# A quantised FFN activation in thirds with integer conversions, and tokenizer global scores from premultiplied key weights

## The edit

In the tokenizer, a new step `gu` multiplies the global key weights by the query and sums each head's 32 columns into 8, stored beside the value weights. `gkv` then multiplies by 264 columns instead of 512 and gives the scores directly. The sum over the four windows in `gsoft norm` is two additions instead of one strided reduction. Two one-element activations (`spare`) are added on ScalarE, one Exp after the last `red root` and one Sqrt after the last `soft exp`. The scheduler counts 0.4 us instead of 0.12 us from the end of a TensorE step to its reader, so that the list comes out in another order.

In the FFN, rounding is done by writing to int32 tensors instead of adding `MAGIC`, in one instruction instead of two (the last rounding, of `o`, stays as it was). The work after the gate product goes in three pieces of 1280 columns instead of two of 1920, with a maximum taken for each piece. Each global maximum is spread to all partitions by one matmul against the identity instead of a transpose and a second matmul. The weight transposes behind the gate product use four PSUM banks instead of two, eight of them stand ahead of the third global maximum and the others ahead of the fourth. The rounded copy of `e_up` and its split move into the gate product's time. `QUANT` and `ROUND` move the rounding of two FFN weight matrices to later copies of the first attention.

```diff
-            at = max([free[key[0]]] + [n if isinstance(n, float) else done[n] + 0.12 if n in done else BIG for n in needs]
+            at = max([free[key[0]]] + [n if isinstance(n, float) else done[n] + (0.4 if n[0] == "PE" else 0.12) if n in done else BIG for n in needs]
...
+    part(dve, "gu", 0, 1.4, 11.0, [(dve, "gq", 0), TOKW])
...
-        shared("gkv", w, 1.75, e + 4.5, [(dve, "lozT", w), (dve, "gq", 0)], dve, 1.4, (), ("trn",))
+        shared("gkv", w, 1.0, e + 4.5, [(dve, "lozT", w), (dve, "gu", 0)], dve, 0.7, (), ("trn",))
...
-QUANT, ROUND = {1: 0, 3: 1}, {7: 0}
+QUANT, ROUND = {3: 0, 7: 1}, {11: 0}
...
+THIRDS = [slice(c * 2 * S * P, (c + 1) * 2 * S * P) for c in range(3)]
...
+        def whole(ap):
+            name = ap.tensor.name + " i"
+            if name not in twins:
+                twins[name] = place(*buffers[ap.tensor.name], I32).tensor
             return bass.AP(tensor=twins[name], offset=ap.offset, ap=ap.ap)
...
-            return b % 2
+            return b % 2 if b < FFN_BATCHES else (b - FFN_BATCHES) % 4
         def turn_batch(pe, b):
-            if b >= 2:
-                batches_kept(pe, b - 1)
+            if b < FFN_BATCHES + 4:
+                batches_kept(pe, max(b - 1, 0) if b < FFN_BATCHES else FFN_BATCHES)
+            else:
+                batches_kept(pe, b - 3)
...
-            for i, (w, hi) in enumerate(((e_gate, e_gate_hi), (e_up, e_up_hi))):
+            for i, (w, hi) in enumerate(((e_up, e_up_hi), (e_gate, e_gate_hi))):
                 pool.wait_ge(ew_hi_set, i + 1)
-                pool.wait_ge(ff_prod, i + 1)
+                if i == 1:
+                    pool.wait_ge(ff_prod, 6)
                 split(w, hi).then_inc(ew_lo_set, 1)
...
-                            pe.wait_ge(ld_tokw, 16 * 5)
+                            pe.wait_ge(gu_set, 1)
                         pe.wait_ge(ln_kept, LN[({"gq": "cls", "q": "red", "gkv": "loz"}[step], i)] + 1)
-                        w = {"gq": g_wq, "q": t_wq, "gkv": g_wkv}[step]
+                        w = {"gq": g_wq, "q": t_wq, "gkv": g_wkv[:, :, C - LH:2 * C]}[step]
...
-                pe.transpose(bank(6)[0:1, 0:P], gm[:, :], ident[:, :]).then_inc(gmax_row, 1)
-                pe.wait_ge(gmax_one, i + 1)
-                pe.matmul(bank(7, 1), ones[0:1, :], gm[0:1, :], start=True, stop=True).then_inc(gmax_all, 1)
+                pe.matmul(bank(6, P), gm.to_broadcast([P, P]), ident[:, :], start=True, stop=True).then_inc(gmax_row, 1)
...
-            for b in range(FFN_BATCHES, len(WB)):
+            for b in range(FFN_BATCHES, FFN_BATCHES + 8):
                 turn_batch(pe, b)
             global_max(3)
+            for b in range(FFN_BATCHES + 8, len(WB)):
+                turn_batch(pe, b)
             global_max(4)
...
+                    if (step, i) == ("red root", NW - 1):
+                        act.wait_ge(zero_set, 1)
+                        nc.scalar.activation(spare, zero_col, ACT.Exp)
...
+                    if i == NW - 1:
+                        nc.scalar.activation(spare, zero_col, ACT.Sqrt)
...
+                if n == 12:
+                    act.wait_ge(ld_moe, 16 * 6)
+                    nc.scalar.copy(rounded(e_up_hi), e_up).then_inc(ew_hi_set, 1)
+            for c, sl in enumerate(THIRDS):
+                act.wait_ge(gate_q, c + 1)
+                nc.scalar.activation(sig[:, sl], whole(gate)[:, sl], ACT.Sigmoid, scale=qsc[:, 2:3]).then_inc(sig_made, 1)
+                act.wait_ge(sig_made, c + 1)
+                nc.scalar.activation(whole(sig)[:, sl], sig[:, sl], ACT.Copy, scale=65536.0).then_inc(sig_ready, 1)
+            for b in range(FFN_BATCHES, FFN_BATCHES + 8):
+                keep_batch(act, nc.scalar.copy, b, wt_kept)
+            act.wait_ge(q_third, 1)
+            for sl in THIRDS[1:]:
+                nc.scalar.activation(whole(sig)[:, sl], sig[:, sl], ACT.Copy, scale=qinv[:, 3:4]).then_inc(third_scaled, 1)
             act.wait_ge(ff_mm, 24)
             nc.scalar.copy(rounded(e_gate_hi), e_gate).then_inc(ew_hi_set, 1)
-            for b in range(FFN_BATCHES, len(WB)):
+            for b in range(FFN_BATCHES + 8, len(WB)):
                 keep_batch(act, nc.scalar.copy, b, wt_kept)
-            act.wait_ge(q_third, 1)
-            sl = slice(3 * S * P, 6 * S * P)
-            nc.scalar.activation(sig[:, sl], sig[:, sl], ACT.Copy, bias=MAGIC, scale=qinv[:, 3:4]).then_inc(third_scaled, 1)
             act.wait_ge(wt_kept, len(WB))
-            for w, hi in ((e_up, e_up_hi), (rT, rT_hi), (shT, shT_hi)):
+            for w, hi in ((rT, rT_hi), (shT, shT_hi)):
...
-                        link(nc.vector.tensor_tensor(tmp[:, :], o[:, 0:C], gq[:, :], ALU.mult))
-                        link(nc.vector.tensor_reduce(gs[:, i * LH:(i + 1) * LH], tmp[:, :].rearrange("p (h d) -> p h d", d=LD),
-                                                     AX.X, ALU.add))
-                        nc.vector.tensor_copy(gv[:, i * C:(i + 1) * C], o[:, C:2 * C]).then_inc(win_read, 1)
+                        link(nc.vector.tensor_copy(gs[:, i * LH:(i + 1) * LH], o[:, 0:LH]))
+                        nc.vector.tensor_copy(gv[:, i * C:(i + 1) * C], o[:, LH:LH + C]).then_inc(win_read, 1)
...
+                elif step == "gu":
+                    dve.wait_ge(ld_tokw, 16 * 5)
+                    dve.wait_ge(win_read, SHARED_NO[("gq", 0)] + 1)
+                    wk = gv[:, 0:KC * C].rearrange("p (k n) -> p k n", k=KC)
+                    link(nc.vector.tensor_tensor(wk, g_wkv[:, :, 0:C], gq[:, :].unsqueeze(1).to_broadcast([P, KC, C]), ALU.mult))
+                    nc.vector.tensor_reduce(g_wkv[:, :, C - LH:C], wk.rearrange("p k (h d) -> p k h d", d=LD), AX.X, ALU.add).then_inc(gu_set, 1)
+                    dve.wait_ge(gu_set, 1)
...
-                    nc.vector.tensor_reduce(agg[:, :], gv[:, :].rearrange("p (k n) -> p n k", k=NW), AX.X, ALU.add).then_inc(agg_ready, 1)
+                    link(nc.vector.tensor_tensor(gv[:, 0:2 * C], gv[:, 0:2 * C], gv[:, 2 * C:NW * C], ALU.add))
+                    nc.vector.tensor_tensor(agg[:, :], gv[:, 0:C], gv[:, C:2 * C], ALU.add).then_inc(agg_ready, 1)
...
-                nc.vector.tensor_reduce(gm[0:1, :], bank(6)[0:1, 0:P], AX.X, ALU.max).then_inc(gmax_one, 1)
-                dve.wait_ge(gmax_all, i + 1)
+                link(nc.vector.tensor_reduce(gtop, bank(6, P), AX.X, ALU.max))
                 if fold_ is None:
-                    link(nc.vector.tensor_scalar(qsc[:, i:i + 1], bank(7, 1), 1.0 / 32767.0, 1e-12, ALU.mult, ALU.max))
+                    link(nc.vector.tensor_scalar(qsc[:, i:i + 1], gtop, 1.0 / 32767.0, 1e-12, ALU.mult, ALU.max))
                     link(nc.vector.reciprocal(qinv[:, i:i + 1], qsc[:, i:i + 1]))
                 else:
-                    link(nc.vector.tensor_scalar(qsc[:, i:i + 1], bank(7, 1), fold_, 1.0 / 32767.0, ALU.mult, ALU.mult))
-                    link(nc.vector.tensor_scalar(qsc[:, i:i + 1], qsc[:, i:i + 1], 1e-12, None, ALU.max))
+                    unit, step = fold_
+                    link(nc.vector.tensor_scalar(qsc[:, i:i + 1], gtop, step, 1e-12, ALU.mult, ALU.max))
...
-                        link(to_integers(up, 1))
-            halves = [slice(half * 3 * S * P, (half + 1) * 3 * S * P) for half in range(2)]
-            for sl in halves:
-                to_integers(gate[:, sl], 2).then_inc(gate_q, 1)
-            dve.wait_ge(gate_q, 2)
-            for half, sl in enumerate(halves):
-                dve.wait_ge(sig_ready, half + 1)
-                link(nc.vector.tensor_scalar(sig[:, sl], sig[:, sl], MAGIC + 65535.0, MAGIC, ALU.min, ALU.subtract))
-                m = nc.vector.tensor_tensor(sig[:, sl], sig[:, sl], gate[:, sl], ALU.mult)
-                if half == 0:
-                    link(m)
-            m.then_inc(ff_prod, 1)
-            dve.wait_ge(ff_prod, 1)
-            nc.vector.tensor_reduce(gm, sig, AX.X, ALU.max, apply_absolute_value=True).then_inc(gmax_part, 1)
+                        nc.vector.tensor_scalar(whole(up), up, qinv[:, 1:2], None, ALU.mult).then_inc(up_whole, 1)
+            for sl in THIRDS:
+                nc.vector.tensor_scalar(whole(gate)[:, sl], gate[:, sl], qinv[:, 2:3], None, ALU.mult).then_inc(gate_q, 1)
+            dve.wait_ge(gate_q, 3)
+            for c, sl in enumerate(THIRDS):
+                dve.wait_ge(sig_ready, c + 1)
+                nc.vector.scalar_tensor_tensor(out=sig[:, sl], in0=whole(sig)[:, sl], scalar=65535.0, in1=whole(gate)[:, sl],
+                                               op0=ALU.min, op1=ALU.mult).then_inc(ff_prod, 1)
+                dve.wait_ge(ff_prod, c + 1)
+                m = nc.vector.tensor_reduce(pmax[:, c:c + 1], sig[:, sl], AX.X, ALU.max, apply_absolute_value=True)
+            link(m)
+            nc.vector.tensor_reduce(gm, pmax[:, 0:3], AX.X, ALU.max).then_inc(gmax_part, 1)
             link(nc.vector.tensor_scalar(fold[:, 0:1], qsc[:, 2:3], 1.0 / 65536.0, None, ALU.mult))
```

(65 more changed lines are left out.)

## What the kernel has to compute

```python
gkv = _ln(local_out, ga_ln_kv_g, ga_ln_kv_b) @ ga_wkv
gkv = gkv.reshape(b, hw, 2, H8, DH).transpose(2, 0, 3, 1, 4)
gk, gv = (gkv[0], gkv[1])
gattn = jax.nn.softmax(jnp.einsum('bhd,bhnd->bhn', gq * scale, gk), axis=-1)
gagg = jnp.einsum('bhn,bhnd->bhd', gattn, gv).reshape(b, 1, C)
cls_out = cls + gagg @ ga_proj_w + ga_proj_b
patch_out = local_out @ mod_w + mod_b
```

```python
def act_qdq(x):
    qmax = 2.0 ** (ACT_BITS - 1) - 1.0
    scale = jnp.maximum(jnp.max(jnp.abs(x)) / qmax, 1e-12)
    return jnp.clip(jnp.round(x / scale), -qmax - 1.0, qmax) * scale
x = act_qdq(x)
up = act_qdq(x @ lpbq_dequant(w_up).T)
gate = act_qdq(x @ lpbq_dequant(w_gate).T)
sig = fixed_qdq_u16(jax.nn.sigmoid(gate))
gate = act_qdq(gate * sig)
o = act_qdq(gate * up)
return o @ lpbq_dequant(w_down).T
```

## The kernel as it stood

| what | value |
|---|---|
| median of three executions | 516.65 us |
| profiled execution: its own time | 518.58 us |
| profiled execution: span of the trace | 516.6 us |
| mean granted TensorE clock (1 is full speed) | 0.903 |
| TensorE matmul busy | 440.9 us (85%) |
| VectorE busy | 340.5 us (66%) |
| ScalarE busy | 213.5 us (41%) |
| GpSimd busy | 157.7 us (31%) |
| the chain that ended last, by engine | TensorE 77%, VectorE 14%, ScalarE 4% |

### One profiled run, no edit

How to read it: one execution, slowest core, us unless ns; L and a number is a source line. 1 busy time by engine, 2 the same in 40 slices (tenths; PEclk the granted TensorE clock), 3 DMA queues, 4 the chain that set the end, 5 groups by cost and what they waited for, 6 DMA issues and landing times.

```text
span 516.6 us, 9313 instructions
## 1 busy us (share of the span) xinstructions
PE 440.9 (85%) x3555; PEld 380.3 (74%) x3555; DVE 340.5 (66%) x785; ACT 213.5 (41%) x426; POOL 157.7 (31%) x128
## 2 busy tenths in 40 slices
PE   2999999999999899639999996982529959998996
PEld 1789999988988779319877884981418539996896
DVE  2374785786687668456377776487887487877534
ACT  1354445535535835302133614337731445742420
POOL 1273237426614920007400530200334000173530
PEclk9999999999999999657999997895659977997799
DMA  8924620000220500023000007900000000000000
GB/s 301 375 88 167 230 81 1 2 1 1 69 96 0 165 20 1 0 81 100 3 4 3 3 1 226 208 1 0 0 1 0 0 1 1 1 1 1 1 21 31
DMA packets 21963, 29.56 MB, mean 57 GB/s; under 512 B 9425, under 2 KB 17521, under 8 KB 21921
## 3 DMA queue, kind: packets, MB, share of 16 engines
q1 hardware_dynamic: 21920, 28.98, 17.1%
HBM read 28.32 MB, written 0.66 MB: 56 GB/s over the span
## 4 chain that ended last, share of the span: by engine, by line
PE 77%; DVE 14%; ACT 4%; issue 2%; DMA 2%; POOL 0%; SPq 0%; DVEq 0%; ACTq 0%
PE psum L372 45%; PE psum L1512 4%; PE psum L1365 3%; PE psum L1171 3%; PE psum L1426 3%; PE psum L1253 2%; DMA at<-in_x_dram 2%; PE psum L764 2%; PE psum L1440 2%; PE psum L1336 2%; PE psum L1315 2%; PE psum L1187 1%; PE psum L1487 1%; PE psum L1262 1%; PE psum L1271 1%
## 5 line engine op out<-in xcount | busy, mean ns | idle before, releaser
L372 PE MATMUL psum<-at,at 118*128 118x256 f32 (+7 forms) x1482 | 267.9, 336 | 4.9 <-DVE at L1774 1.6
L372 PEld LDWEIGHTS psum<-at,at 128*128 128x128 f32 (+1 forms) x1482 | 230.4, 201 | 20.5 <-DVE at L2190 2.7
L1036 POOL TENSOR_TENSOR at<-at,at 128x384 fp32r<-128x384 f32 (+6 forms) x46 | 65.8, 1450 | 151.0 <-ACT at L1707 50.2
L1774 DVE TENSOR_TENSOR at<-psum,at 118x512 fp32r<-118x512 f32 x45 | 31.0, 689 | 18.6 <-ACT at L1527 18.2
L1078 POOL TENSOR_TENSOR at<-at,at 128x256 f32<-128x256 f32 x28 | 21.1, 753 | 57.4 <-ACT at L1535 57.2
L1586 ACT COPY at<-psum 128x512 f32<-128x512 f32 x36 | 21.1, 586 | 31.6 <-PE psum L372 31.0
L1527 ACT CAST at<-psum 118x512 fp32r<-118x512 f32 x45 | 26.5, 592 | 17.6 <-PE psum L1171 16.9
L1171 PE MATMUL psum<-ident,at 128*118 128x128 f32 x180 | 28.1, 282 | 1.4 <-POOL at L1053 0.8
L1535 ACT COPY at<-psum 128x256 f32<-128x256 f32 x36 | 13.4, 372 | 36.9 <-PE psum L372 36.7
L1053 POOL COPY at<-at 128x1764 f32<-128x1764 f32 x12 | 19.9, 1662 | 27.8 <-PE psum L1171 14.6
L1171 PEld LDWEIGHTS psum<-ident,at 128*118 128x118 f32 x180 | 22.3, 141 | 6.8 <-issue 3.1
(11 more groups left out here) (248 smaller groups left out, 692.4 us busy)
## 6 DMA issues: line engine op xcount, KB each, us to landing
at<-in_x_dram SPq DMA_DIRECT2D x6, 2016.0 KB, 9.2
at<-in_L_attn_wq_dram SPq DMA_DIRECT2D x1, 1024.0 KB, 4.8
at<-in_L_attn_wk_dram SPq DMA_DIRECT2D x1, 1024.0 KB, 6.9
at<-in_L_attn_wv_dram SPq DMA_DIRECT2D x1, 1024.0 KB, 4.9
at<-in_L_attn_wo_dram SPq DMA_DIRECT2D x1, 1024.0 KB, 7.7
at<-in_L_ffn_gate_w_dram SPq DMA_DIRECT2D x2, 512.0 KB, 7.8
at<-in_L_ffn_up_w_dram SPq DMA_DIRECT2D x2, 512.0 KB, 8.7
at<-in_L_ffn_down_w_dram SPq DMA_DIRECT2D x1, 1024.0 KB, 7.7
```

The costliest lines, as they stand in the source:

```text
L372: m = pe.matmul(out, rounded(l), rounded(r), start=(n == 0), stop=(n == len(terms) - 1))
L1036: return nc.gpsimd.tensor_tensor(rounded(w), w, rounded(hi), ALU.subtract)
L1774: nc.vector.tensor_tensor(rounded(xT_lo[i % XT][0:CK, :]), bank(i % 2)[0:CK], rounded(xT[i % XT][0:CK, :]), ALU.subtract).then_inc(turned_ ...
```

## Forecast, written ahead of the run

Chains of dependent steps, not a full engine, were taken to set the time where the change acts. The tokenizer's 6 us and the FFN's 7 us summed to 13 us less, 503.5 us, with a range of 499 to 511 us.

## Timing with the edit

Faster: a run takes 3.0% less time than it did.

The changed kernel takes 502.66 us, the median of four executions (502.24 to 510.24), against 517.24 us for the kernel before. The ratio is 0.9704 with a 95% interval of 0.9651 to 0.9757: 3.0% faster. The execution of 510.24 us, at a lower mean clock, is not in the ratio.

What follows compares the result with a forecast made beforehand.

Steps and rivals of the forecast that it cites:

- the rival that the prediction named: Earlier tokenizer windows: a list order starves TensorE while early table loads merely move; costs some 15 us, ends near 518 us.
- FFN, about 7 us: Gate's scale to third maximum's spread: 18.7 us falls to about 11.5 us, a gain of about 7 us.
- ScalarE becomes the limit: FFN behind the gate product, in thirds: six ScalarE pieces of 1280 columns take about 7.6 us, behind 0.9 us.
- The next product: FFN product after the gate product: keeps its length, since its maximum still comes at the end.
- The three late maxima: FFN: each of the three late maxima spreads about 0.5 us faster.
- Integer writes: FFN rounding to int32: if the writes ran at half rate, they would cost under 1 us.
- The narrower gkv at the tokenizer's end, 1.6 us: Last gkv product, 264 columns instead of 512: saves about 1.6 us of 3.75 us.
- the smaller VectorE steps, 1.4 us: Tokenizer's end: dropped score product and reduction and cheaper sum over windows save about 1.4 us more, an estimate.
- The two table loads, up to 2.6 us: Tokenizer's end: loads of 1.28 us for last softmax and root, called early by added activations, save up to 2.6 us.
- The earlier windows and the new list, about zero, give or take 2 us: Earlier windows: narrower gkv saves under 1 us TensorE each against about 1.3 us VectorE; list order gives or takes 2 us.

## Afterwards

### Why the prediction was right in its sum and where its terms missed

**The sum.** It forecast 13 us less, rounded to 503.5 us; 14.6 us less were measured, 502.66 us. That the two lie so close is in part luck. Between the profiled executions the tokenizer gave 10.0 us where 6 us were counted, and the attention with the first FFN products gave 2.4 us where nothing was counted; against that the tail lost 2.7 us, for which there was no term either. An order that starves TensorE, the rival that the prediction named, did show with only a part of the change in place, in waits of 2.5 to 3.3 us, but not in the changed kernel.

**The main cause.** Two things made the kernel faster. The FFN's steps behind the gate product went from 34.4 to 27.7 us; the FFN part alone took 8.1 us off the time (ratio 0.9843). The tokenizer gave 10.0 us in the profiled execution: 3.7 us ahead of the last window's products, which needs the narrow gkv and the new list together, 3.1 us in its last steps at like clock, 2.4 us where TensorE kept its higher clock for longer, and the rest, 0.8 us, ahead of the first softmax and of the last one. The 3.1 us are measured without the two early activations: there the clock fell at the same step as in the kernel before, and from the last softmax to the attention it took 28.44 us against 31.54 us, and 26.03 us in the changed kernel. Against this the tail lost 2.7 us, because the shared scheduler put it in a worse order.

**FFN, about 7 us.** The size held: 6.7 us. The reason was partly off. The step that failed is "ScalarE becomes the limit", with the third maximum spread 11.5 us after the gate's scale. It took 13.6 us, against 18.7 us before, so this step gave 5.1 us and not 7.2 us; the quicker spread of the maxima and the next product gave the remaining 1.7 us. ScalarE's six pieces did take 7.8 us, near the 7.6 us forecast, but VectorE is the limit: from its first product to its last maximum it is busy without a gap, two instructions of 1.49 us for each third, and TensorE's transposes ahead of the third maximum end at the same moment. The rows give the integer writes a larger part in the 5.1 us than the prediction, which counted on the thirds: VectorE's work up to the end of that maximum fell by 4.2 us, from 15.4 to 11.2 us, since a rounding is one pass instead of two and the clipping goes with the product, and its idle time fell by 0.7 us. The moved transposes were needed as well: before, the matmul that spreads the maximum started 0.9 us after VectorE was done, behind transposes. No run takes the three apart. The next product kept its length, 9.4 us against 9.7 us from its first instruction to the fold of its maxima, as forecast. The three late maxima spread 0.2 to 0.9 us faster each, around the 0.5 us forecast.

**Integer writes.** The prediction allowed for half rate, at a cost under 1 us; none came. A conversion of 3840 columns to int32 takes 2.22 us, the float one before took 2.22 us. The Trainium skill ("VectorE: DVE Perf Modes", Mode 2×_2P) says that an operation such as `tensor_scalar`, whose only tensor source is in SBUF, can use both read ports and reaches twice the rate even for 32-bit data, which an operation with two tensor sources can't. The trace agrees: 1280 columns take 0.88 us with one source, int32 written, and 1.49 us with two. The maximum over 1280 columns takes 1.49 us as well, though it has one source.

**The narrower gkv at the tokenizer's end, 1.6 us, and the smaller VectorE steps, 1.4 us.** Both right at like clock. The product took 2.10 us for 264 columns in a trace where the clock had fallen, against 3.75 us. The dropped score product and reduction and the cheaper sum over windows gave 0.7 us each. In the profiled execution the product took 1.13 us, since the clock was still at its higher level. The prediction had no term for the clock.

**The two table loads, up to 2.6 us.** Half right. The Exp load left the line: without the two early activations the way to the last softmax is 1.4 us longer. The Sqrt load was worth nothing at the lower clock: with it and without it the same two transposes are 3.85 us apart, because the mod product on TensorE (for the patch output), 2.05 us, lies beside it and ends later; at the higher clock its worth is not shown. The prediction took a load that an engine waits for as one that the end waits for. The Trainium skill ("ScalarE: Activation LUTs", What ACT_TABLE_LOAD costs) puts a load at about 1283 ns; the trace agrees with 1.28 us.

**The earlier windows and the new list, about zero, give or take 2 us.** This step failed: up to the last window's products 3.7 us were gained. With the tokenizer's old list alone put back the kernel took 514.08 us, 11.4 us more, of which 6.8 us lie ahead of the last window's products and 3.5 us in the last steps, at the lower clock. But the order is not a gain by itself: the new list alone in the kernel before took 521.55 us, 0.85% slower, and the changed kernel with the wide gkv put back took 512.49 us. In both, TensorE waits 2.5 us at the end of the third window, for columns that VectorE turns out late, and then has the wide product to do ahead of the last window's products. The kernel before waits 0.75 us there, and the changed kernel, with the narrow product and the list made for it, not at all. What else in the list takes part was not taken apart.

**The tail, not in the prediction at all.** It spoke of the list order only for the tokenizer. The changed line stands in the scheduler that also orders the tail. With 0.12 us put back for the tail's list alone, the tail fell from 135.0 to 132.0 us, while its median time, 502.57 us, stayed, as its trace had lost the higher clock at the tokenizer's end. In all, the four kernels with the tail's old list take 132.0 to 132.7 us there, the four with its new list 135.0 to 136.4 us. Two of TensorE's places of waiting there cost 1.1 and 2.1 us less with the old list. The best of those executions took 499.49 us, where the changed kernel at the same mean clock took 502.24 us.

### What to carry to other kernels

When a line in a shared scheduler is changed, every list that it makes has changed: compare all of them before counting. A list made from estimated lengths answers to a shorter step by another order, so the step's own saving and the order can't be priced apart; here the order alone was slower, the step in the old order was slower than the kernel before at the place that counts, and both together gained. A load or wait counts only if nothing else that runs beside it ends later, so follow the second-longest way too.

### What the runs showed of the hardware

The same tokenizer instructions, in two kernels that differ only behind them, took 26.03 and 29.27 us from the last softmax to the attention. In the first TensorE held the higher clock from 204 to 212 us, in which it was busy for 4.8 of 8 us; in the second it was at the lower one for most of that stretch, busy for 5.0 of 8 us. In both, a dense row of products had ended just before. The difference of 3.2 us is larger than most terms of the sum, and the medians of the two kernels, 502.66 and 502.57 us, hide a difference of 3 us in their tails behind it. The Trainium skill ("TensorE: Matmul & The Clock Gate", What's actually happening) gives two rates of TensorE's clock, 1.2 and 2.4 GHz; the traces agree with 1.10 and 2.05 us for the same four products. What decided here when the clock fell is open.
